# Second layer's biases moved from bias matmuls into the weights of a two-layer kernel

**Profile.** The page is one execution under the profiler, slowest core; times in us unless marked ns, Lnnn a source line. Parts: engine busy times, 40 slices in busy tenths (PEclk is TensorE's granted clock), DMA queues, the critical chain, the costliest instruction groups (busy, mean ns, idle before and its releaser), DMA issues.

```text
span 383.5 us, 5741 instructions
## 1 busy us (share of the span) xinstructions
PE 325.3 (85%) x1658; PEld 257.6 (67%) x1658; DVE 292.9 (76%) x810; ACT 197.6 (52%) x347; POOL 236.4 (62%) x287
## 2 busy tenths in 40 slices
PE   1879659998799969998899969998799969995962
PEld 0547437877678847876688857877688858873641
DVE  2766957699678987699578977699678974896682
ACT  3786426942576426842586426942586327811402
POOL 6257423498448865598348865598448855693192
PEclk9999768999899999999699989999899989998996
DMA  7800000000000001000100000000000001000000
GB/s 230 251 1 0 2 2 0 3 0 2 27 1 2 1 0 30 1 2 0 28 2 1 2 1 27 2 1 3 27 1 2 1 0 29 0 0 3 0 27 27
DMA packets 7284, 7.06 MB, mean 18 GB/s; under 512 B 812, under 2 KB 5828, under 8 KB 7254
## 3 DMA queue, kind: packets, MB, share of 16 engines
q1 hardware_dynamic: 7254, 6.70, 5.9%
HBM read 4.60 MB, written 2.10 MB: 17 GB/s over the span
## 4 chain that ended last, share of the span: by engine, by line
PE 43%; POOL 24%; DVE 12%; issue 8%; ACT 2%; POOLq 1%; DVEq 0%; ACTq 0%
PE bank L295 39%; POOL sum L1494 8%; DVE xn L968 6%; POOL sum L1499 5%; POOL act_l L1486 4%; PE bank L305 4%; POOL sel L1504 2%; POOL rs L1439 2%; DVE prod L1198 1%; ACT act_h L679 1%; DVE st L955 1%; DVE qk L1129 1%; DVE qk_sum L1120 1%; POOL ohw L1465 0%; POOL ve L1435 0%
## 5 line engine op out<-in xcount | busy, mean ns | idle before, releaser
L1486 POOL TENSOR_TENSOR act_l<-act_c,act_h 128x512 fp32r<-128x512 f32 x64 | 83.8, 1320 | 51.8 <-ACT act_h L679 51.2
L1066 DVE TENSOR_TENSOR act_c<-act_s,bank 128x512 f32<-128x512 f32 x64 | 43.7, 683 | 26.7 <-ACT act_s L732 9.5
L732 ACT ACTIVATE act_s<-bank,vec 128x512 f32<-128x512 f32 x72 | 49.5, 687 | 24.9 <-PE bank L295 24.6
L1494 POOL TENSOR_TENSOR sum<-prod 128x512 f32<-128x512 f32 x32 | 43.3, 1353 | 16.8 <-DVE prod L1198 16.8
L679 ACT ACTIVATE act_h<-act_c 128x512 fp32r<-128x512 f32 x64 | 39.2, 623 | 18.3 <-PE bank L295 14.6
L968 DVE TENSOR_SCALAR xn<-xs,mv,rs 128x128 f32<-128x128 f32 x64 | 43.8, 743 | 5.0 <-POOL rs L1439 5.0
L295 PE MATMUL bank<-row_s,ones_s 128*128 128x512 f32 (+1 forms) x104 | 42.0, 404 | 5.8 <-ACT attT L679 4.8
L1198 DVE TENSOR_TENSOR prod<-bank,mask 128x512 f32<-128x512 f32 x64 | 42.6, 674 | 0.0
L295 PE MATMUL bank<-xh,wup_h 128*128 128x512 f32 x72 | 34.8, 483 | 0.0
L295 PE MATMUL bank<-act_h,wdn_h 128*128 128x512 f32 x72 | 30.0, 417 | 3.3 <-POOL act_l L1486 3.3
L295 PE MATMUL bank<-xl,wup_h 128*128 128x512 f32 x72 | 32.3, 449 | 0.0
(11 more groups left out here) (166 smaller groups left out, 810.5 us busy)
## 6 DMA issues: line engine op xcount, KB each, us to landing
out<-xs SPq DMA_DIRECT2D x8, 256.0 KB, 2.3
wup<-w_up SPq DMA_DIRECT2D x1, 576.0 KB, 3.9
wdn<-w_dn SPq DMA_DIRECT2D x1, 576.0 KB
wex<-w_ex SPq DMA_DIRECT2D x1, 512.0 KB
cst<-consts SPq DMA_DIRECT2D x1, 281.5 KB, 3.0
xs<-x SPq DMA_DIRECT2D x1, 256.0 KB, 2.6
wqkv<-w_qkv SPq DMA_DIRECT2D x1, 192.0 KB
wpj<-w_pj SPq DMA_DIRECT2D x1, 64.0 KB, 3.6
```

The lines of the kernel that those rows point to most:

```text
L732: nc.scalar.activation(act_s[k][:, :], UP[k % 2][:, :], ACT.Silu, bias=vec[:, V_UP + e:V_UP + e + 1]).then_inc(s_silu, 1)
L1066: v.tensor_tensor(act_c[k % NC][:, :], act_s[k][:, :], CB[:, :], ALU.mult).then_inc(s_scaled, 1)
L1486: g.tensor_tensor(act_l[k % NR][:, :], src[:, :], act_h[k % NR][:, :].bitcast(F32), ALU.subtract).then_inc(s_act_l, 1)
L1494: g.tensor_tensor(sum4[b][:, :, :], prod[b][:, 0], prod[b][:, 1], ALU.add).then_inc(s_sum4, 1)
```

**Timings so far.**

- median of 3 runs: 383.67 us (383.48 to 387.76)
- the profiled execution: 385.32 us, span 383.5 us
- TensorE matmul (PE): 325.3 us busy, 85%, 1658 matmuls
- VectorE (DVE): 292.9 us, 76%
- GpSimd (POOL): 236.4 us, 62%
- ScalarE (ACT): 197.6 us, 52%
- granted TensorE clock, mean: 0.939
- chain that ended last: PE 43%, POOL 24%, DVE 12%, issue 8%, ACT 2%
- matmuls `bank<-row_s,ones_s`: 104, 42.0 us busy, 404 ns mean

**Computes.**

```python
x = L0_attn_ids                                   # (8, 512, 128)
xn = _layernorm(x)                                # (x - mean) / sqrt(var + eps), no scale or shift
s = _L0_attn_ref(xn, ...)                         # causal attention without softmax
g = _silu(_L0_ffn_ref(xn, ...))                   # 8 experts (top 2) and a shared one
x = x + s * g
xn = _layernorm(x)
# second layer, attention: q, k, v = xn @ W.T + b; softmax of q and k over 8 features
# per head; linear attention; out @ Wp.T + bp
s = _L1_attn_ref(xn, L1_attn_Wq, L1_attn_bq, ..., L1_attn_Wp, L1_attn_bp)
# second layer, FFN: h = relu(xn @ W1 + b1); logits = h @ W2 + b2; sel = argmax;
# out = xn @ expert_W[sel] + expert_b[sel]
g = _silu(_L1_ffn_ref(xn, L1_ffn_W1, ..., L1_ffn_expert_W, L1_ffn_expert_b))
x = x + s * g
```

**Modification.** One is added to each normalised feature, in ScalarE's copy `xh1` (by a bias operand of ones) and in `xl1` (subtraction with 1.0 added first). For a weight column w with bias b, (xn + 1) . w' = xn . w' + sum(w'). With w' = w + (b - sum(w))/128 the sum of w' is b, and the sum of a normalised row is zero, so the result is xn . w + b. The numbers b - sum(w) are made on chip: fp32 matmuls of a matrix of -1 by the weights, plus a matmul of the bias row, in three groups (`mean`) on TensorE; VectorE adds them, divided by 128, to the weights (`centre`) before they are split. The router's first weight is treated likewise, without a bias. The bias matmuls of QKV and of the experts are no longer there; that of the projection is.

```diff
+        minus = sb("minus", [P, P])
...
-                mm(o, ones_s[:, :], row_s[:, R_QKV:R_QKV + 3 * C], stop=False)
-                mm(o, xh1[:, s], wqkv_h[:, :], False, False)
+                mm(o, xh1[:, s], wqkv_h[:, :], True, False)
...
-                mm(o, ones_s[:, :], row_s[:, R_EXP + half * 4 * C:R_EXP + (half + 1) * 4 * C], stop=False)
-                mm(o, xh1[:, s], wex_h[:, h], False, False)
+                mm(o, xh1[:, s], wex_h[:, h], True, False)
...
+            def mean(n):
+
+                if n == 0:
+                    pe.wait_ge(s_late_in, 16 * 6)
+                    pe.wait_ge(s_rows_zero, 1)
+                    pe.wait_ge(s_rows_ready, 1)
+                    mm(L0[:, 0:3 * C], minus[:, :], wqkv[:, :], stop=False)
+                    mm(L0[:, 0:3 * C], ones_s[:, :], row_s[:, R_QKV:R_QKV + 3 * C], start=False)
+                    mm(L0[:, 3 * C:3 * C + F1], minus[:, :], wr1[:, :]).then_inc(s_mean_ps, 1)
+                else:
+                    if n == 2:
+                        pe.wait_ge(s_mean_in, 2)
+                    o = [L1, L0][n - 1][:, :]
+                    h = slice((n - 1) * 4 * C, n * 4 * C)
+                    mm(o, minus[:, :], wex[:, h], stop=False)
+                    mm(o, ones_s[:, :], row_s[:, R_EXP + (n - 1) * 4 * C:R_EXP + n * 4 * C], start=False).then_inc(s_mean_ps, 1)
...
                 m_down(0, 7)
+                mean(0)
+                mean(1)
                 m_down(0, 8)
                 a_out(1)
+                mean(2)
                 m_pT(0)
...
-                identity(xh1[:, :], L0[:, :]).then_inc(s_xh1, 1)
+                identity(xh1[:, :], L0[:, :], bias=vec[:, V_UNIT:V_UNIT + 1]).then_inc(s_xh1, 1)
...
-                v.tensor_tensor(xl1[:, :], L0[:, :], xh1[:, :].bitcast(F32), ALU.subtract).then_inc(s_xl1, 1)
+                v.scalar_tensor_tensor(xl1[:, :], L0[:, :], 1.0, xh1[:, :].bitcast(F32), ALU.add, ALU.subtract).then_inc(s_xl1, 1)
...
+            def centre(n, parts):
+
+                dve.wait_ge(s_mean_ps, n)
+                for w, z in parts:
+                    v.scalar_tensor_tensor(w, z, 1.0 / C, w, ALU.mult, ALU.add).then_inc(s_mean_in, 1)
+                nmean[0] += len(parts)
+                dve.wait_ge(s_mean_in, nmean[0])
...
                 stack(row_s[0:2, :], row_r, row, cst[0:2, C_M2:C_M2 + 1])
+                dve.wait_ge(s_w_split, nsplit[0])
+                dve.sem_inc(s_rows_ready, 1)
                 v.memset(vv[:, :, C:C + 1], 1.0)
                 v.memset(hT[F1:F1 + 1, :], 1.0)
+                centre(1, [(wqkv[:, :], L0[:, 0:3 * C]), (wr1[:, :], L0[:, 3 * C:3 * C + F1])])
                 split(wqkv_h, wqkv_l, wqkv)
                 split(wr1_h, wr1_l, wr1)
+                centre(2, [(wex[:, 0:4 * C], L1[:, :])])
+                centre(3, [(wex[:, 4 * C:8 * C], L0[:, :])])
                 split(wex_h, wex_l, wex).then_inc(s_l1_ready, 1)
...
                 g.memset(mhalf[:, :], -0.5).then_inc(s_memset_ready, 1)
+                g.memset(minus[:, :], -1.0)
```

More of the change, by code:

```diff
@@ L37 @@
 NCONST = C_ONE + 128
-V_UP, V_PR, V_PROJ, V_SHD, V_B1 = 0, EX, EX + 1, EX + 2, EX + 3
-NVEC = EX + 4
+V_UP, V_PR, V_PROJ, V_SHD, V_B1, V_UNIT = 0, EX, EX + 1, EX + 2, EX + 3, EX + 4
+NVEC = EX + 5
 R_QKV, R_EXP, R_PROJ = 0, 3 * C, 3 * C + E * C
@@ L155, in build_program @@
         s_l1_ready = sem("s_l1_ready")
+        s_rows_ready = sem("s_rows_ready")
+        s_mean_ps = sem("s_mean_ps")
+        s_mean_in = sem("s_mean_in")
         s_consts_ready = sem("s_consts_ready")
@@ L1238, in wdn_parts @@
                 split(wdn_h, wdn_l, wdn).then_inc(s_wdn_ready, 1)
+            def centre(n, parts):
[4 more added lines that the diff above has]
+                dve.wait_ge(s_mean_in, nmean[0])
+            nmean = [0]
             def late_parts():
@@ L1645 @@
     vecs[0:F1, V_B1] = a["L1_ffn_b1"]
+    vecs[:, V_UNIT] = 1.0
     rows1 = np.concatenate([a["L1_attn_bq"], a["L1_attn_bk"], a["L1_attn_bv"], a["L1_ffn_expert_b"].reshape(-1)]
```

**Forecast.** TensorE was taken to bound each iteration from 141 to about 165 us, then VectorE to 177. From 383.7 us, 8.4 gained and 7 lost in the head gave 382.3, likeliest 382 us, range 376.5 to 387.

**After the run.** The kernel now needs 1.0% more time.

The changed kernel took 389.71 us (median of 4, 387.70 to 390.43) against 383.66 us before; the ratio is 1.0105 with an interval of 1.0059 to 1.0150. The change made the kernel slower, by about 4 us going by the ratio; the medians are 6 us apart. 382 us had been forecast, with a range up to 387 us.

The account below looks back on a forecast made before the run.

Parts of the forecast that it names:

- a gain of 8.4 us: Rounds and last item: removing 96 bias matmuls gains 7.7 us in seven rounds plus 0.7 us at the last item's start.
- its slower end, 388.7 us: TensorE drops to its lower clock more often, half a round's gain goes, head loses 9 us: 383.7 - 4 + 9.
- The head, forecast at 7 us lost: Before the second layer: the added mean work delays pT from 46.33 to about 53.7 us, nearly all of it lost.
- The forecast's 4 us for the first two groups of means: In the head: 384 + 64 + 512 columns and two bias rows take about 4 us at half speed, to 46.4.
- The rounds, forecast at 1.1 us gained in each of seven: Each of seven rounds gets 1.1 us shorter without its bias matmuls, 7.7 us together.
- TensorE set the pace in the first half of a round: From 141 to about 165 us TensorE, busy 9.88 of 10.00 us, sets the pace; biases removed there save 1.2 us.
- The added bias and scalar operands cost nothing on this path: In the rounds' chain of waits: the operands that add one to the features were claimed to cost nothing.
- The last item, forecast to gain 0.7 us: At the last item's start: removing its bias matmuls gains 0.7 us.

**Why the prediction was wrong.**

The main cause of the slower time is the work added in the head. Added alone, with every bias matmul kept, it made the kernel 1.78% slower (1.00 to 2.56), about 7 us; removing the bias matmuls alone, without that work, left the time as it was (ratio 0.9994, 0.9955 to 1.0032). The prediction had the cost nearly right and set against it a gain of 8.4 us that was not there. The sum that it gave for its slower end, 388.7 us, lies near the measured 389.71 us by luck: it put 9 us on the head and left a gain of 4 us, where the traces show 5.5 us for the head, a gain of 2.8 us in the rounds and a loss of 2.3 us in the last item.

**The head, forecast at 7 us lost: right in mechanism, 5.5 us in the trace.** VectorE had been forecast to form the first product of the second layer's chain (pT) at 53.7 us instead of 46.33 us; it did so at 52.96 us, after 3.19 us of idling for the third group of means. Of these 6.6 us the chain lost 5.5: before, TensorE was still on the next item's attention at half clock when pT was ready and took it up at 48.18 us; after, it waited for pT and began at 53.70 us. That slack had not been subtracted. The forecast's 4 us for the first two groups of means came out (3.8 us, 42.61 to 46.45) with some luck: its own figure, 0.26 us per 128 fp32 columns at full clock, gives 4.7 us at half clock with the two bias rows.

**The rounds, forecast at 1.1 us gained in each of seven: the step that failed.** The forecast said that TensorE set the pace in the first half of a round because it was busy 9.88 of 10.00 us, and took what it would save there, 1.2 us, for a gain of the round. In the traces the six full rounds gained 2.9 us together and the seventh nothing; at full clock a round gained 0.13 us, so the six owe the removal about 0.8 us, and the rest goes with where the half clock fell. Two readings show why the busy share misled.

First, those 10 us of the kernel before began at 151.50 us, 0.12 us ahead of the end of a wait: TensorE had stood still for 0.34 us, until 151.62 us, for the features (`xn`) of the next item. One of the round's twelve bias matmuls lay ahead of it. Without them TensorE was busy 9.84 of 10.00 us in the same place, and waited for the same input. A round of the kernel after, at full clock up to there:

```profile
197.02 0.40 PE L299 MATMUL bank<-combT,sel_s 128*128 128x512 f32 x1
198.32 0.66 PE L309 MATMUL bank<-cst,xn 128*128 128x128 f32 x4 [0.91 <-DVE xn L991]
```

a round with all bias matmuls, also at full clock up to there (the kernel with the head's work alone):

```profile
113.28 0.66 PE L309 MATMUL bank<-cst,xn 128*128 128x128 f32 x4 [0.77 <-DVE xn L993]
```

and the kernel before, with 3.4 us of that part of the round at half clock:

```profile
150.88 0.40 PE L295 MATMUL bank<-combT,sel_s 128*128 128x512 f32 x1
151.62 0.66 PE L305 MATMUL bank<-cst,xn 128*128 128x128 f32 x4 [0.34 <-DVE xn L968]
```

At full clock the wait was 0.77 us with the bias matmuls and 0.91 us without; at half clock TensorE's longer matmuls fill part of it. Taking that item's statistics earlier on VectorE, a change of order alone, ended the wait and took 0.84 us off this part of a round at full clock, with the bias matmuls (9.66 to 8.82 us) and without (9.75 to 8.91 us): the input of those transposes, and not the bias matmuls, held it. The kernel before became 2.9% faster by it (ratio 0.9714), about 11 us, of which 0.84 us in six rounds is 5 us and the rest goes with a higher clock. About 4 us came off the changed kernel by the same move.

Second, behind that wait a second chain is nearly as long as TensorE's work. ScalarE is as full as TensorE there: busy 7.1 of 7.2 us with the bias matmuls and without, 1.28 us of it the load of a function table. The same 10 us of the kernel before showed it too, 8.67 us beside TensorE's 9.88. In rounds at full clock (mean 1.00 and 0.99, with the statistics taken earlier), 41.00 us with the bias matmuls and 40.87 us without, TensorE reached the next item's attention output 0.93 us earlier (25.87 against 26.80 us into the round), not far from the 1.2 us forecast. ScalarE's output for which GpSimd waits (`act_h`) came 0.08 us later all the same (18.09 against 18.01 us into the round), and 0.48 us earlier only behind that stretch. Part of this lead went on VectorE. Its multiplication that ends the softmax, in the rounds from 188.58 us after and from 141.20 us before, first after:

```profile
214.81 0.74 POOL L1537 TENSOR_TENSOR sum<-sum 128x256 f32<-128x256 f32 x1
214.92 1.70 DVE L1152 TENSOR_TENSOR qk<-qk,qk_rs 128x1024 f32<-128x1024 f32 x1
```

and before:

```profile
168.59 1.21 DVE L1129 TENSOR_TENSOR qk<-qk,qk_rs 128x1024 f32<-128x1024 f32 x1
...
168.63 1.78 POOL L1499 TENSOR_TENSOR sum<-sum 128x256 f32<-128x256 f32 x1
```

After, GpSimd's addition starts first, 0.11 us ahead, and the VectorE operation is stretched, 1.70 instead of 1.21 us; before, VectorE started first by 0.04 us, and the addition took 1.78 us instead of 0.74. It is so in each of the six rounds of both kernels, and in the two rounds at full clock. The Trainium skill, "SBUF — State Buffer", section "Who interferes with whom", says that a VectorE instruction with two SBUF inputs contends with a GpSimd instruction that reads SBUF, and that the order of issue decides which one blocks; these rows agree.

Behind it GpSimd's next sum over the experts waits for VectorE's product (`prod`). In the round at full clock with the bias matmuls, from 262.77 us, and in the one without, from 269.20 us:

```profile
291.30 1.66 POOL L1494 TENSOR_TENSOR sum<-prod 128x512 f32<-128x512 f32 x1 [0.20 <-DVE prod L1198]
```

```profile
297.64 1.65 POOL L1532 TENSOR_TENSOR sum<-prod 128x512 f32<-128x512 f32 x1 [0.81 <-DVE prod L1221]
```

That is 28.53 and 28.44 us into the round: 0.09 us is left of the lead, and GpSimd's additions, its `rs` and VectorE's normalisation go on from there to the end of the round almost without a gap. The chain that ended last says the same. In the four traces with the bias matmuls in the rounds TensorE has 42 or 43% of it and GpSimd 23 to 25%; in the four without, TensorE has 15 to 17% and GpSimd 31 or 32%. TensorE did hold parts of the round, as forecast, but with its work gone the next chain left the round only 0.13 us shorter.

**"The added bias and scalar operands cost nothing on this path": wrong by 0.09 us a round.** ScalarE's copy of the features took 0.60 us and takes 0.69 us with the bias operand, and what stands behind it in ScalarE's queue at the start of a round moves by as much (1.71 to 1.80 us into a round at full clock).

**The last item, forecast to gain 0.7 us: it lost 2.3 us, through the clock.** In the profiled executions TensorE was at half clock (1.2 of 2.4 GHz) for 3.4 us at the start of the last item before the change and for 13.7 us after it (from 2.3 us ahead of the item's first transposes), although there was less to do. The prediction had named the clock as the way to a slower end, but in the rounds. The last item, 14 us from its start, before:

```profile
350.09:364.09 14.00, 12.53 (x57) 9.72 (x58) 7.14 (x27) 5.17 (x11) 1.35 (x2) 0.88 0.00 0
```

and after:

```profile
352.76:366.76 14.00, 13.06 (x45) 10.10 (x45) 5.28 (x23) 4.78 (x10) 0.00 (x0) 0.59 0.00 0
```

TensorE counts as busier after (13.06 us, 45 records against 57): at half clock a matmul of 512 columns starts 0.43 us after the one before it, at full clock 0.23 us. In eight traces of eight kernels this stretch was 3.4 to 6.8 us wherever the item had its bias matmuls and 10.2 to 13.7 us wherever it had not, and taking them out of the last item alone lengthened it from 3.4 to 10.2 us. Over many executions the effect on the time stays open: with the matmuls put back into the last item alone the changed kernel took 389.99 us, no less than without them. It isn't known whether the clock is then lost elsewhere.

**What to carry to other kernels.**

Before work is taken off an engine that looks full, compare the engines in that stretch: if a second one is as full, or a wait for another engine's result stands in it, however short, the saving becomes a longer wait at that point. Work moved from every round into the head has to be charged in full where the head's chain is serial; here the rounds gave back 2.8 us of 5.5. An operation early in another engine's queue, such as the statistics of the next item, can be worth more than all the matmuls of one kind (here about 11 us, part of it through the clock, against none).

**What the runs showed of the hardware.**

The granted clock differs from execution to execution of one kernel, and the time goes with it: the kernel before took 380.8 us at a mean clock of 0.956 and 385.5 us at 0.932 on the same chip. A single trace shows one of these.

Fewer matmuls can mean a lower clock and no time gained. With the bias matmuls left out and the head as before, ten executions had a mean clock of 0.912 to 0.942 and 19 of the kernel before 0.928 to 0.956, at the same time (ratio 0.9994). With the statistics taken first, four executions with the bias matmuls had a mean clock of 0.963 to 0.973 and ten without them, and with the head's work, 0.920 to 0.937. In the last item TensorE was recorded as busy 7.20 of 7.34 us and stayed at half clock all that time:

```profile
356.76:364.10 7.34, 7.20 (x22) 5.59 (x23) 1.61 (x14) 1.16 (x3) 0.00 (x0) 0.50 0.00 0
```

The Trainium skill, "TensorE: Matmul & The Clock Gate", section "What's actually happening", says that the throttled clock is the default and that activity releases it. The traces agree with the direction, since the stretches were shorter with the extra matmuls; a busy share read from the records was not enough to foretell the release.
